# A graph network on one core: loops written out, and two comparison operands kept in PSUM

### Which function is being tuned?

```
for _ in range(2):                       # hyperbolic rounds, "passes" 0 and 1
    head_emb, tail_emb, rel_emb = e[head], e[tail], relation_emb[relation_type]
    res = relu(logmap(project(mobius_add(expmap(tail_emb, expmap0(head_emb)),
                                         expmap(rel_emb, expmap0(head_emb)))), expmap0(head_emb)))
    e = l2_normalize(zeros.at[head].add(res) / counts)
x = layernorm(...)
for t in range(2):                       # passes 2 and 3
    agg = segment_sum(concat(x[col], x[row], edge_attr) @ msg_W[t].T + msg_b[t], row)
    x = gru_cell(agg, x, ...)
for two blocks of two SAGE layers:       # passes 4 to 7
    h = segment_sum(h[src], dst) / degree @ W_l + b + h @ W_r
```

### What was edited?

Every hardware loop of every engine becomes a Python loop, so that the instructions of all turns stand one behind the other; waits compare with constants; the increment of the `tick` semaphore behind each wait goes. The dense sweeps are listed one by one, in the same order. In the adjacency stage the small operand of the two kinds of 128x4096 comparison is read from PSUM; for one of them a copy of 128x32 elements is added for every group.

```diff
-        def await_reg(eng, who, s, v):
-            eng.wait_ge(s, v)
-            eng.sem_inc(tick[who], 1)
+        def until(eng, s, v):
+            if v > 0:
+                eng.wait_ge(s, v)
...
-        heavy_on = [flat_x[:, 1024 + P * k:1024 + P * k + P] for k in range(2)]
+        heavy_on = [bank[2][:, P * k:P * k + P] for k in range(2)]
+        ps_own_keys = [bank[2][:, 2 * P + G * h:2 * P + G * h + G] for h in range(2)]
...
                 dve.drain().then_inc(key_made, 1)
+                V.tensor_copy(ps_own_keys[h], ekey[h])
...
-                V.tensor_tensor(same[h], keys_on[h].rearrange("p (t e) -> p t e", e=P), over(ekey[h], P), ALU.is_equal)
+                V.tensor_tensor(same[h], keys_on[h].rearrange("p (t e) -> p t e", e=P), over(ps_own_keys[h], P), ALU.is_equal)
...
# by_heavy, unchanged as text; heavy_on is now in PSUM
                 for k, v in enumerate((srcf[h], dstf[h])):
                     V.tensor_tensor(by_heavy[k], over(v, P), heavy_on[k].unsqueeze(1).to_broadcast([P, G, P]), ALU.is_equal)
...
-                with pe.Fori(0, ITERS - 1) as i:
+                for i in range(0, ITERS - 1):
                     fetch_group(m, i, 1)
                     sum_group(m, 2 * i, 0)
...
-                for _, _, widths, turns, before_ in shape.walk():
-                    if turns == 1:
-                        sweep(before_, None, widths[0])
-                    else:
-                        with pe.Fori(0, turns) as i:
-                            for s, w in enumerate(widths):
-                                sweep(before_ + s, i, w)
+                for s, (_, _, w) in enumerate(shape.sweeps):
+                    sweep(s, w)
```

More of the change, by code:

```diff
@@ L98, with __init__ @@
 class Shape:
-    def __init__(self, units, stages):
+    def __init__(self, units, sweeps):
         self.units = units
-        self.stages = stages
+        self.sweeps = sweeps
         self.n = len(units)
[L106 to L114, removed]
 def far_sources(half_, k):
@@ L124 @@
 ALONG = Shape([(None, k0, kn, list(range(k0, k0 + kn))) for k0, kn in in_units(ADJ_ROWS, 26)],
-              [(1, 42, (8,), 1), (1, 0, (7, 7), 3), (0, 48, (6,), 1), (0, 0, (8, 8), 3)])
+              [(1, 42, 8)] + [(1, 7 * c, 7) for c in range(6)] + [(0, 48, 6)] + [(0, 8 * c, 8) for c in range(6)])
 AGAINST = Shape([(v, k0, kn, [far_sources(v, k) for k in range(k0, k0 + kn)])
                  for v in range(2) for k0, kn in in_units(BACK_ROWS[v], 14)],
-                [(None, 90, (8,), 1), (None, 0, (8, 7), 6)])
+                [(None, 90, 8)] + [(None, 15 * (c // 2) + 8 * (c % 2), 8 - c % 2) for c in range(12)])
 def near_place(half_, c):
@@ L422, in units_before @@
         def units_before(m):
-            return sum(v.n * v.sweeps for v in [ALONG] * min(m - 2, 2) + [AGAINST] * max(m - 4, 0))
+            return sum(v.n * len(v.sweeps) for v in [ALONG] * min(m - 2, 2) + [AGAINST] * max(m - 4, 0))
         def sweeps_before(m):
-            return sum(v.sweeps for v in [ALONG] * min(m - 2, 2) + [AGAINST] * max(m - 4, 0))
+            return sum(len(v.sweeps) for v in [ALONG] * min(m - 2, 2) + [AGAINST] * max(m - 4, 0))
         def group_of(n):
@@ L473, in _ @@
             sp.wait_ge(fill_here, 16)
-            with sp.Fori(0, GROUPS) as g:
+            for g in range(0, GROUPS):
                 sp.dma_start(pv[bass.ds(g, 1)].rearrange("a q t k -> (a q) t k"), fill).then_inc(filled, 16)
@@ L555, in run_pass @@
                         load_hot(m, 0, h, u, False)
-                with sp.Fori(1, ITERS) as i:
+                for i in range(1, ITERS):
                     for h in range(2):
-                        await_reg(sp, "sp", S["gathered", m][h], i * (G * 16))
-                        await_reg(sp, "sp", hot_made, 4 * i + (m * HOT + 2 * h - 2))
+                        until(sp, S["gathered", m][h], i * (G * 16))
+                        until(sp, hot_made, 4 * i + (m * HOT + 2 * h - 2))
                         load_pay(i, h)
-                        await_reg(sp, "sp", S["coefficients", m], MIXES * 2 * i + MIXES * (h - 1))
+                        until(sp, S["coefficients", m], MIXES * 2 * i + MIXES * (h - 1))
                         load_rel(i, h)
@@ L587, in store_unit, with load_unit @@
-                def store_unit(half_, step, i, j, at, w):
-                    _, k0, kn, _ = shape.units[j]
-                    kn = min(kn, NB - k0)
[L591 to L597, removed]
+                def load_unit(s, j):
+                    (half_, c0, w), (v, k0, kn, _) = shape.sweeps[s], shape.units[j]
+                    step = done + shape.n * s + j
+                    sp.wait_ge(unit_free, step + 1)
+                    sp.dma_start(ring[step % RING][:, 0:kn, 0:w * P],
+                                 mats[half_ if v is None else v][:, k0:k0 + kn, P * c0:P * c0 + P * w]).then_inc(unit_here[step % RING], 16)
@@ new lines, in store_unit @@
+                def store_unit(s, j):
+                    (half_, c0, w), (_, k0, kn, _) = shape.sweeps[s], shape.units[j]
+                    kn = min(kn, NB - k0)
+                    unit = shape.n * s + j
+                    sp.wait_ge(out_act, unit + 1)
+                    sp.wait_ge(out_dve, unit + 1)
+                    sp.dma_start(back[half_][P * c0:P * c0 + P * w, P * k0:P * k0 + P * kn].rearrange("(c p) d -> p c d", p=P),
+                                 turned_out[unit % 2][:, 0:w * kn * P].rearrange("p (c d) -> p c d", c=w)).then_inc(out_stored[unit % 2], 16)
@@ L599, in store_x3 @@
                 def store_x3():
                     sp.dma_start(table_lin.rearrange("(b p) c -> p b c", p=P), x3[:, 0:NB, :]).then_inc(x3_stored, 16)
-                def stage_(half_, c0, widths, before_, i):
-                    behind = []
-                    for s, w in enumerate(widths):
[L606 to L618, removed]
@@ L620, in run_dense @@
                 if turning:
                     store_x3()
-                for half_, c0, widths, turns, before_ in shape.walk():
-                    if turns == 1:
[L624 to L627, removed]
+                for s in range(len(shape.sweeps)):
+                    for j in range(shape.n):
+                        load_unit(s, j)
+                        if shape.n * s + j == RING - 1 and not turning:
+                            store_x3()
+                        if turning and j >= 2:
+                            store_unit(s, j - 2)
+                    if turning:
+                        for j in (shape.n - 2, shape.n - 1):
+                            store_unit(s, j)
@@ L641, in store_steps @@
                 v = dst.rearrange("(b p) c -> p b c", p=P)
-                with sp.Fori(0, NITERS) as i:
-                    await_reg(sp, "sp", s, i + (before_ + 1))
+                for i in range(0, NITERS):
+                    until(sp, s, i + (before_ + 1))
                     sp.dma_start(v[:, bass.ds(i * KB, KB), :], srcv[:, bass.ds(i * KB, KB), :]).then_inc(stores, 16)
@@ L728, in _ @@
             pool.wait_ge(filled, GROUPS * 16)
-            with pool.Fori(0, GITERS) as i:
+            for i in range(0, GITERS):
                 for h in range(2):
-                    await_reg(pool, "pool", staged, 2 * i + (h + 1))
+                    until(pool, staged, 2 * i + (h + 1))
                     for c in range(HC):
@@ L757, in gather @@
             def gather(m, i, h):
-                await_reg(pool, "pool", loaded[h], 16 * i + ((m + 1) * LOADED + 16))
-                await_reg(pool, "pool", rows_free, 2 * i + (m * FREE + h + 1))
+                until(pool, loaded[h], 16 * i + ((m + 1) * LOADED + 16))
+                until(pool, rows_free, 2 * i + (m * FREE + h + 1))
                 for t in range(G):
@@ L776, in run_pass @@
                 gather(m, 0, 1)
-                with pool.Fori(0, ITERS - 1) as i:
+                for i in range(0, ITERS - 1):
                     for h in range(2):
@@ L821, in rank @@
             def rank(i, h):
-                await_reg(pe, "pe", hot_ready, 2 * i + (h + 1))
+                until(pe, hot_ready, 2 * i + (h + 1))
                 for c in range(NCH):
@@ L842, in q_step @@
                 one, two, made = ps_q[0]
-                await_reg(pe, "pe", S["q_staged", 0], i + 1)
+                until(pe, S["q_staged", 0], i + 1)
                 for j in range(KB):
@@ L975, in _ @@
                     degrees(k, 0, h, h + k == 0)
-            with pe.Fori(1, NITERS + 1) as i:
+            for i in range(1, NITERS + 1):
                 for h in range(2):
@@ L981, in _ @@
                 q_step(i - 1)
-            with pe.Fori(NITERS + 1, GITERS) as i:
+            for i in range(NITERS + 1, GITERS):
                 for h in range(2):
@@ L1020, in fetch @@
             def fetch(m, g, h, q):
-                await_reg(pe, "pe", S["fetch_copied", m], g * QG + (q + 2))
-                await_reg(pe, "pe", sel_copied, g * QG + (m * TURNS + q + 1))
```

(84 more changed lines are left out.)

125 lines of the change are left out of this document (48 added, 77 removed).

### What does the profiler show before the change?

How to read it: one execution, slowest core, us unless ns; L and a number is a source line. 1 busy time by engine, 2 the same in 40 slices (tenths; PEclk the granted TensorE clock), 3 DMA queues, 4 the chain that set the end, 5 groups by cost and what they waited for, 6 DMA issues and landing times. The chain is left out here.

```text
span 22544.4 us, 302048 instructions
## 1 busy us (share of the span) xinstructions
PE 12710.9 (56%) x103818; PEld 11283.5 (50%) x103819; DVE 8510.4 (38%) x15488; ACT 2879.7 (13%) x5263; POOL 8346.1 (37%) x6810
## 2 busy tenths in 40 slices
PE   2222225333322555555555555488777788878887
PEld 1111114333322444444444444388677687878787
DVE  4444446444442555555455555501434400010101
ACT  0000000000001222222122222100343300000000
POOL 4444447888886555554455555300000000000000
PEclk6555556555555555555555555599999999999998
DMA  9600014333332222222222222297899697989798
GB/s 358 272 1 1 1 32 111 77 77 77 77 71 45 71 69 72 71 71 62 69 70 70 70 71 71 54 339 271 297 334 340 236 336 273 316 294 347 263 322 305
DMA packets 2131032, 3586.46 MB, mean 159 GB/s; under 512 B 554444, under 2 KB 1429728, under 8 KB 2037429
## 3 DMA queue, kind: packets, MB, share of 16 engines
q1 hardware_dynamic: 1732405, 3389.59, 42.5%
q0 software_dynamic: 397504, 181.65, 6.6%
HBM read 2672.91 MB, written 907.26 MB: 159 GB/s over the span
## 5 line engine op out<-in xcount | busy, mean ns | idle before, releaser
L762 POOL DMA_INDIRECT room<-table_hyp,pay x3328 | 3430.5, 1031 | 1116.5 <-issue 984.3
L1026 PE MATMUL pair<-room,side 128*128 x6656 | 1688.3, 435 | 2973.9 <-ACT side L1354 2432.6
L1121 PE MATMUL pair<-room,side 128*128 128x192 bf16 x30694 | 3049.1, 250 | 508.0 <-DMA side<-back 327.1
L749 POOL DMA_INDIRECT adj<-sc x1664 | 2962.8, 1781 | 791.9 <-issue 485.3
L1026 PEld LDWEIGHTS pair<-room,side 128*128 128x128 f32 x6656 | 1480.7, 327 | 3287.6 <-issue 3287.6
L1121 PE MATMUL pair<-room,onehot 128*128 128x192 bf16 x31058 | 3006.1, 247 | 110.4 <-DMA onehot<-back 74.8
L1121 PEld LDWEIGHTS pair<-room,side 128*128 128x128 f16 x30694 | 2664.5, 100 | 593.3 <-issue 453.8
L1121 PEld LDWEIGHTS pair<-room,onehot 128*128 128x128 f16 x31058 | 2629.1, 98 | 193.7 <-issue 138.1
L791 POOL DMA_INDIRECT sc<-table_lin,heavy_idx x6 | 5.7, 950 | 6957.4 <-DMA table_lin<-room 6957.4
L734 POOL DMA_INDIRECT payload<-room x1600 | 1554.9, 972 | 1685.7 <-DVEq L1706 1094.9
L2254 DVE TENSOR_REDUCE acc<-pair 128x384 f32 (+2 forms) x314 | 145.3, 526 | 4300.0 <-PE pair L1121 4296.7
(11 more groups left out here) (437 smaller groups left out, 18105.7 us busy)
## 6 DMA issues: line engine op xcount, KB each, us to landing
onehot<-back SPq DMA_DIRECT2D x308, 1024.0 KB, 7.7
side<-back SPq DMA_DIRECT2D x280, 1024.0 KB, 7.7
onehot<-back SPq DMA_DIRECT2D x264, 896.0 KB, 7.1
side<-back SPq DMA_DIRECT2D x240, 896.0 KB, 7.3
onehot<-head_hots SPq DMA_DIRECT2D x208, 1024.0 KB
adj<-xs SPq DMA_DIRECT2D x99, 1728.0 KB
adj<-xs SPq DMA_DIRECT2D x99, 1600.0 KB
side<-adj SPq DMA_DIRECT2D x148, 1024.0 KB, 8.6
```

The lines of the kernel that those rows point to most:

```text
L749: pool.indirect_dma_start(out=adj_flat[q // 2][:, :], out_offset=bass.IndirectOffsetOnAxis(ap=edge_to[i % 2][q][:, t:t + 1], axis=0), in_= ...
L762: pool.indirect_dma_start(out=rows[:, h, t, :], out_offset=None, in_=table_hyp[:, :], in_offset=bass.IndirectOffsetOnAxis(ap=pay[:, h, t, ...
L1026: last = nc.tensor.matmul(ps_head[:, j * TW:j * TW + TW], sel_t[:, q % 2, j * P:j * P + P], flat_tab[:, bass.ds(b * TW, TW)], start=True, ...
L1121: last = nc.tensor.matmul(banks[c // 2][:, D3 * (c % 2):D3 * (c % 2) + D3], block_, x3[:, sources[k], :], start=j + k == 0 and c % 2 == 0, ...
```

### How fast was the old version?

| what | value |
|---|---|
| median of three runs | 22558.81 us |
| the profiled execution: its own time, its span | 22546.55 us, 22544.4 us |
| busy: PE, DVE, POOL, ACT | 12710.9, 8510.4, 8346.1, 2879.7 us |
| 2900 to 7900 us (adjacency): busy PE, DVE, POOL | 1922.19, 2241.50, 3619.04 us |
| 8350 to 11700 us (pass 0 and into pass 1): busy PE, DVE, POOL | 1834.68, 1700.75, 1666.78 us |
| 18200 to 22544 us (passes 4 to 7): busy PE, DMA share | 3619.31 us, 0.88 |
| instruction fetch: packets and MB on its two queues | 735 and 12.04, 388 and 3.18 |

### Faster or slower?

Run time went down by 5.5%.

The changed kernel takes 21313.41 us (median of four runs, 21307.71 to 21324.17) against 22562.22 us before, measured again beside it. The ratio is 0.9447, with a 95% interval of 0.9431 to 0.9464: 1249 us less, where 579 us were forecast.

A forecast was written before the change was run, and what follows sets the result against it. POOL was taken to bound the adjacency stage; no bound was named for the whole kernel. From 22559 us, 400 (adjacency), 125 (dense jumps) and 50 (sort) were subtracted, giving about 21980 us, range 21200 to 22380 us.

The forecast's parts named there:

- low end: The range's lower bound, 21200 us, which holds some shortening of the pause in passes 0 and 1.
- The passes stay unchanged: Passes 0 and 1: ACT's 34.75 us pause comes in both halves of a loop's turn, so no gain was counted.
- Adjacency, 400 us: Adjacency stage: PSUM operands bring every POOL call to 1.54 + 0.30 us, about 460 us less over 1664 calls, counted as 400.
- Dense passes, 125 us: Dense sweeps: written-out loops remove perhaps 3.5 of PE's 5.16 us stop at some 36 jumps back, 125 us.
- The sort, 50 us: Sort: 20 turns of a chain through DVE and PE; 50 us may go there.
- The strongest way to the other side: Straight code fetched late beside the gathers, 10 us more per group, ends near 23000 us; slower by over 0.2%: 0.14.

### Why was the prediction right in direction and wrong in size?

The forecast was 21980 us, between 21200 and 22380; measured were 21313 us, inside the range but more than twice the forecast gain. That it lies in the range is owed to a low end that allowed for some shortening of the passes' pause without a reason for it. The main cause of the measured outcome is the dropped increment behind each wait: with the increments put back into the changed kernel everywhere but in the dense sweeps, passes 0 and 1 take 7726 instead of 7029 us and the whole 22101 us. Of the 1239 us between the two traces the passes have 645, the dense part 269, the adjacency stage 242 and the sort 80.

*The passes stay unchanged: this step failed.* The prediction saw that in every group ACT waits 34.75 us while only POOL's gathers go on, found that the pause falls in both halves of a loop's turn, concluded that a jump is not its reason, and therefore left 7674 us of passes as they were. The jump was rightly ruled out: straight code with increments is as slow as the loops. But the change also removed 18916 semaphore increments, 7311 of them in the passes, and the prediction put them at nothing without a word. The pause is a wait for increments by PE that arrive late while gathers run, and it vanishes with one gather of 32. With the own increments gone PE's sum is announced 9.4 us after its last matmul in the median group instead of 23.3 us, and DVE does part of its chain inside the pause. DVE's stops at its own drains, 967 us in the changed kernel against 79 us, take a good part of that back. The increments also cost 2.8 us a group with one gather of 32 (4860 us of passes against 5155). And PE's steps come closer together: the copy and matmul step that repeated every 3.10 us before takes 2.71 us at the same granted clock of 0.50, and after a few of them the clock is granted at 0.84 over 8 us, where it was 0.50 throughout before. The passes' 645 us are the sum; how it divides between the earlier increment, the shorter step and the clock was not separated, but for one part: with the loops and increments of all engines but PE back, the clock stays at 0.57 and the passes take 232 us more. Whether the semaphore's update or the instruction added for it does the harm, and why gathers delay other engines' increments and DVE's own drains, is open: the trace shows the waits, not the path.

*Adjacency, 400 us: right mechanism, over-sized.* POOL's calls were stretched by comparisons with both operands in SBUF, and with the small one in PSUM every call takes 1.54 us. With these operands alone in the kernel before the stage fell from 3643 to 3397 us. The Trainium skill, in SBUF — State Buffer, section "SBUF: two separate sides", says that a DVE operation with two SBUF inputs and a GpSimd operation that reads SBUF need the same port pair, and that whichever starts first holds it for the whole instruction while the other is blocked. The traces agree: a call took 5.39 us beside such a pair of comparisons and ended 1.4 us after the first of them, and takes 1.54 or 1.55 us beside the new ones. What was mis-sized is the assumption that every call would follow the one before it after 0.30 us. Each of the four streams must wait for its last DMA to land, and faster calls run into that: this wait rose from 91 to 246 us and took 155 of 394 us back.

*Dense passes, 125 us: the stop at the loop's turn was real, the term under-sized.* The prediction took 3.5 of the 5.16 us of idle PE at every second sweep for 36 turns. The stop is gone: PE's waits without a cause in the sweeps' matmuls, 34 of them before and 22 of these of 4.9 to 7.2 us, fell from 138.4 to 0.5 us. Each of the six streams of sweeps has six turns and became 28 to 31 us shorter (one 49 us), 197 us in all or about 5.5 us a turn. The 59 us beyond these waits are not assigned: the sweeps lost their increments together with their loops, and no run has one without the other. The other 72 us came from the GRU and SAGE stages between, whose loops and increments the sum left out. The Trainium skill, in Runtime: NRT & Kernel Launch, section "Instruction fetch mechanics", says that a taken branch breaks the sequential prefetch of code; the gap at the loop's turn, and its absence in straight code, agree.

*The sort, 50 us* was 80 us. With the increments put back it took 3227 of the 3241 us of before, with one gather of 32 in the passes 3212 us; kernels with the changed sort took 3127 to 3180 us. So the increments are the larger part of it, but the share is uncertain by some tens of us.

*The strongest way to the other side* was that straight code, fetched turn by turn, would be held up beside the gathers. The first half came true: over most of the passes PE's instruction queue, q8, moved 2.77 MB where it was 0.25 MB (it is PE's: with PE's loop alone put back it moves 0.26 MB again). The second did not show: the passes became faster all the same. DVE's stops at its drains are not tied to straight code, as stops of over 1 us add up to 717 us with DVE's loop back too. The rows below are the two instruction queues over the passes, before and then after (packets, MB, share of 16 engines).

```profile
q14 instruction: 157, 1.29, 0.1%
q8 instruction: 15, 0.25, 0.0%
```

```profile
q8 instruction: 169, 2.77, 0.2%
q14 instruction: 175, 1.43, 0.1%
```

### What carries over to other kernels?

List everything that a change removes and price each item, the bookkeeping too: here an increment that nothing waits for, behind each wait, cost up to 697 us in the passes, where the loops themselves cost nothing that shows. A wait of several engines that ends at the same moment, long after its producer by the trace, was here a late increment and no slowness of the producer: look for what runs beside it. An experiment that puts one thing back shows that thing only where it was put back: count it stage by stage before a stage's gain is given to the other. When stretched calls of one engine are removed, look for the next floor, here the landing of each stream's last DMA, before the whole stretch is counted as gain.

### What did the runs show of the hardware?

- While POOL issues a run of 32 gathers, the increment by PE's last summing matmul of a group was recorded 23.3 us after that matmul (median of 104 groups of the kernel before), and DVE, ACT and SP went on together some 4 us after the last gather call (9080.35 and 9084.7 us in one group). With one gather in 32 it was recorded within 0.02 us, and DVE went on as the sum ended.
- The same stretch holds DVE's own drains, which increment nothing: one of them was open for 4.4 us where 0.3 to 0.6 us are usual around it. In the changed kernel DVE's stops of over 1 us add up to 967 us in two passes, with one gather in 32 to 7 us.
- An increment of an own semaphore that no one waits for, with the instruction that carries it, isn't free: 295 us for 7311 of them in the passes even without long runs of gathers, up to about 700 us with them.
- With the increments gone PE's matmuls follow each other more closely (a step of 2.71 us instead of 3.10), and the granted clock rose above 0.50 in the passes: mean 0.57 in the changed kernel, 0.50 with the increments back.
- PE stood still for 4.9 to 7.2 us at 22 of the 36 turns of its sweep loops, and not in straight code. Written-out code of 2.77 MB was fetched beside the gathers, and the passes were 645 us shorter with it.
